# Four ring slots with halved quad loads, and the projections of batch 0 in the last two steps of attention

**Profiler page.** How to read it: one execution, slowest core, us unless ns; L and a number is a source line. 1 busy time by engine, 2 the same in 40 slices (tenths; PEclk the granted TensorE clock), 3 DMA queues, 4 the chain that set the end, 5 groups by cost and what they waited for, 6 DMA issues and landing times.

```text
span 759.9 us, 10792 instructions
## 1 busy us (share of the span) xinstructions
PE 720.2 (95%) x4346; PEld 548.1 (72%) x4346; DVE 311.9 (41%) x507; ACT 226.3 (30%) x364; POOL 264.8 (35%) x240
## 2 busy tenths in 40 slices
PE   3999999999999999997989799989999999999998
PEld 1788888888888888764545456548888888888886
DVE  6521211122135576475767866666312111132111
ACT  4412110021201156514655644573321200121200
POOL 4666640056546366500000200132466520166400
PEclk9999999999999999997989999999999999999999
DMA  7122210022212115857444452010132200031011
GB/s 276 57 83 84 65 47 15 1 68 64 76 56 92 49 43 166 154 184 175 84 85 91 88 115 56 3 44 1 49 104 60 81 27 1 1 110 43 1 55 56
DMA packets 19490, 55.24 MB, mean 73 GB/s; under 512 B 2736, under 2 KB 3248, under 8 KB 17712
## 3 DMA queue, kind: packets, MB, share of 16 engines
q1 hardware_dynamic: 19440, 54.54, 25.3%
HBM read 43.79 MB, written 11.80 MB: 73 GB/s over the span
## 4 chain that ended last, share of the span: by engine, by line
PE 83%; DMA 5%; DVE 3%; ACT 3%; SPq 3%; issue 2%; POOL 1%; ACTq 0%; DVEq 0%
PE ps L1055 23%; PE ps L1057 23%; PE ps L1056 23%; DMA ring<-m_t 4%; PE ps L1294 3%; PE ps L1244 2%; PE ps L1220 2%; ACT probs L712 2%; SPq L440 2%; PE ps L1230 1%; PE ps L1331 1%; SPq L411 1%; DMA x<-x_in 1%; PE ps L1332 1%; PE ps L1338 1%
## 5 line engine op out<-in xcount | busy, mean ns | idle before, releaser
L1055 PE MATMUL ps<-xt_hi,gu_hi 128*128 128x512 f32 x448 | 176.5, 394 | 0.3 <-issue 0.2
L1057 PE MATMUL ps<-xt_lo,gu_hi 128*128 128x512 f32 x448 | 175.1, 391 | 0.0
L1056 PE MATMUL ps<-xt_hi,gu_lo 128*128 128x512 f32 x448 | 174.2, 389 | 0.0
L563 POOL TENSOR_TENSOR act_lo<-act_f,act_hi 128x512 fp32r<-128x512 f32 x56 | 72.8, 1300 | 178.6 <-ACT act_hi L660 178.4
L885 DVE TENSOR_TENSOR act_f<-ps,silu_g 128x512 f32<-128x512 f32 x56 | 38.7, 691 | 225.2 <-PE ps L1057 134.7
L650 ACT ACTIVATE silu_g<-ps 128x512 f32<-128x512 f32 x56 | 33.6, 600 | 300.5 <-PE ps L1057 300.5
L547 POOL TENSOR_TENSOR gu_lo<-raw,gu_hi 128x1024 fp32r<-128x1024 f32 x28 | 69.6, 2484 | 96.6 <-ACT gu_hi L634 58.5
L712 ACT ACTIVATE probs<-ps 128x1024 f32<-128x1024 f32 x80 | 80.3, 1024 | 68.0 <-PE ps L1230 68.0
L1057 PEld LDWEIGHTS ps<-xt_lo,gu_hi 128*128 128x128 f32 x448 | 84.1, 188 | 18.6
L1055 PEld LDWEIGHTS ps<-xt_hi,gu_hi 128*128 128x128 f32 x448 | 84.2, 188 | 18.4 <-issue 1.6
L1056 PEld LDWEIGHTS ps<-xt_hi,gu_lo 128*128 128x128 f32 x448 | 84.1, 188 | 17.7
(11 more groups left out here) (104 smaller groups left out, 898.5 us busy)
## 6 DMA issues: line engine op xcount, KB each, us to landing
raw<-w_gu SPq DMA_DIRECT2D x28, 512.0 KB, 3.2
stacks<-staged SPq DMA_DIRECT2D x32, 256.0 KB
raw<-w_down SPq DMA_DIRECT2D x28, 256.0 KB, 2.6
ring<-stacks SPq DMA_DIRECT2D x16, 288.0 KB
ring<-stacks SPq DMA_DIRECT2D x16, 256.0 KB
raw<-w_qkv SPq DMA_DIRECT2D x6, 512.0 KB, 3.2
ring<-stacks SPq DMA_DIRECT2D x16, 176.0 KB
x<-x_in SPq DMA_DIRECT2D x8, 256.0 KB, 7.6
```

The costliest lines, as they stand in the source:

```text
L563: nc.gpsimd.tensor_tensor(act_los[f][:, slot_of(c), at], act_fs[f][:, n % 2, :], act_his[f][:, slot_of(c), at].bitcast(F32), ALU.subtract) ...
L1055: nc.tensor.matmul(dst, w[0], v[0], start=first, stop=False)
L1056: nc.tensor.matmul(dst, w[1], v[0], start=False, stop=False)
L1057: return nc.tensor.matmul(dst, w[0], v[1], start=False, stop=last)
```

**Starting point.**

- median of 3 runs (lowest to highest): 762.46 us (761.49 to 764.26)
- the profiled execution: its time, its span: 761.64 us, 759.9 us
- TensorE (PE) busy: 720.2 us, 95%
- VectorE, ScalarE, GpSimd busy: 41%, 30%, 35%
- TensorE's waits in 330 to 540 us for shift rows (`ring<-m_t`): 10.8 us in 6 waits, the longest 3.8 us
- window 345 to 360 us: PE busy 10.98 us, granted clock 0.67
- window 375 to 390 us: PE busy 12.56 us, granted clock 0.81
- window 435 to 450 us: PE busy 13.16 us, granted clock 0.89
- window 495 to 510 us (steps 16 and 17): PE busy 12.25 us, ScalarE 13.41 us, granted clock 1.00

**Reference program.**

```python
# ffn:  rmsnorm(x)*ln_w -> silu(gate 1792x512) * up -> down
# attn: q,k,v = split(clip(x @ w_qkv.T, -8, 8)); q,k = layer_norm over 512 each
scores = jnp.einsum('bqhd,bkhd->bhqk', q, k) * scale          # 32 heads of 16
scores = jnp.where(causal, scores + slopes * rel, -jnp.inf)   # ALiBi
attn = jnp.einsum('bhqk,bkhd->bqhd', softmax(scores), v)
attn_out = jnp.einsum('bsd,ed->bse', attn, w_out)

x = x + 0.5 * ffn(layernorm(x))
x = x + attn_out(layernorm(x))
x = x + 0.5 * ffn(layernorm(x))
```

**Modification.** The ring has four slots instead of three. A quad is loaded in two halves of half the bytes, each behind another step's shift rows, one step and a half earlier in terms of need; quad 2 is loaded ahead of the last two `write_staged`, and these now go ahead of the first `load_shift`. The constant rows of the operands are loaded straight into each slot once, and not with every quad. `turn_shift` moves from round 1 to round 0 from step 3 on. The four projections of batch 0 with their additions and norms move to steps 16 and 17 (the first transpose to the end of step 15). ScalarE's copies of four weight pieces go to GpSimd, and the small copy that opens `shift` on VectorE becomes a maximum of two equal operands.

```diff
-RINGS = 3
+RINGS = 4
+AT_AT = {(NG - 1, 4): 0, (NG, 1): 1, (NG, 2): 2, (NG, 4): 3}
+Y_AT = {(NG, 1): 0, (NG, 2): 1, (NG, 3): 2, (NG + 1, 0): 3}
+SCALES_AT = {(NG, 2): 0, (NG, 3): 1, (NG, 4): 2, (NG + 1, 1): 3}
+TURNS_AT = {(NG, 3): 0, (NG, 4): 1, (NG + 1, 0): 2, (NG + 1, 4): 3}
...
+def shift_round(s):
+
+    return None if not 1 <= s <= NG else 1 if s < 3 else 0
...
+            def load_constant(p, e):
+
+                for a, n in ((0, 4), (1, CON_ROWS - 4)):
+                    rows = slice(ROWS * e + 3 * HD, ROWS * e + 3 * HD + n)
+                    sp.dma_start(ring[p][rows, a].rearrange("p t k n -> p (t k n)").bitcast(F32),
+                                 con_rows[2 * p + e, 4 * a:4 * a + n].bitcast(F32)).then_inc(quad_loaded[p], 16)
+
-            def load_quad(Q):
+            def load_quad(Q, e):
 
                 b, i, p = Q // 4, Q % 4, phys_of(Q)
-                if Q == 0:
-                    sp.wait_ge(con_saved, 64)
-                elif Q == 2:
-                    sp.wait_ge(v_done, TILES)
+                if Q in (2, 3):
+                    sp.wait_ge(qk_done, 2 * TILES)
...
                 for t in range(QT):
                     write_staged(t)
-                load_quad(0)
-                load_quad(1)
+                sp.wait_ge(con_saved, 16)
+                for Q in range(2):
+                    for e in range(2):
+                        load_quad(Q, e)
                 write_staged(QT)
                 write_staged(QT + 1)
+                for e in range(2):
+                    load_quad(2, e)
+                write_staged(QT + 2)
+                write_staged(QT + 3)
                 for s in range(1, NG + 1):
                     load_shift(s - 1)
-                    if s == 1:
-                        write_staged(QT + 2)
-                        write_staged(QT + 3)
-                    if s == 2:
-                        load_quad(2)
-                    if s >= 4 and s % 2 == 0 and s // 2 + 1 < QUADS:
-                        load_quad(s // 2 + 1)
+                    if s in (1, 2):
+                        load_quad(3, s - 1)
+                    if s >= 4 and s // 2 + 2 < QUADS:
+                        load_quad(s // 2 + 2, s % 2)
...
-                link(nc.vector.tensor_copy(split[:, :, :, 0, :], m))
+                link(nc.vector.tensor_tensor(split[:, :, :, 0, :], m, m, ALU.max))
...
-                    if i == 1 and 1 <= s <= NG:
+                    if i == shift_round(s) == 1:
                         turn_shift(s - 1)
...
+                    if i == shift_round(s) == 0:
+                        turn_shift(s - 1)
+                    if (s, i) in Y_AT:
+                        project(0, Y_AT[s, i])
                     if i in PV_AT and s >= 2:
                         probs_v(s - 2, PV_AT[i])
-                    if i == NU - 1 and 0 <= s - FIRST_OUT < QT:
-                        attn_turn(0, s - FIRST_OUT)
+                    if (s, i) in AT_AT:
+                        attn_turn(0, AT_AT[s, i])
```

More of the change, by code:

```diff
@@ L59 @@
 QUAD_DMAS = 8 * 16
+FIRST_DMAS = 12 * 16
 WRITES = 4 * 16
@@ L116, in slot_of @@
     return (c + 1) % SLOTS
-FIRST_OUT = GROUPS + 3
 STEPS = range(NG + 2)
@@ L122 @@
 GU_AT = {14: 0, 15: 1}
-TURNS_AT = {(NG, 3): 0, (NG, 4): 1, (NG + 1, 1): 2, (NG + 1, 2): 3}
-LOWS_AT = {(NG, 4): 0, (NG + 1, 1): 1, (NG + 1, 2): 2, (NG + 1, 3): 3}
+AT_AT = {(NG - 1, 4): 0, (NG, 1): 1, (NG, 2): 2, (NG, 4): 3}
+Y_AT = {(NG, 1): 0, (NG, 2): 1, (NG, 3): 2, (NG + 1, 0): 3}
+SCALES_AT = {(NG, 2): 0, (NG, 3): 1, (NG, 4): 2, (NG + 1, 1): 3}
+TURNS_AT = {(NG, 3): 0, (NG, 4): 1, (NG + 1, 0): 2, (NG + 1, 4): 3}
 V_FIRST = 4
@@ L144, in place_units @@
                 taken += 1
-            if i == 1 and 0 <= s - 1 - FIRST_OUT < QT:
-                place(("Y", 0, s - 1 - FIRST_OUT), taken % 3)
+            if (s, i) in Y_AT:
+                place(("Y", 0, Y_AT[s, i]), 1 + taken % 2)
                 taken += 1
     return slot, before, last
+def shift_round(s):
+    return None if not 1 <= s <= NG else 1 if s < 3 else 0
 def segments(parts, first):
@@ L171, in quad_count @@
 def quad_count(Q):
-    return QUAD_DMAS * (Q // RINGS + 1)
+    return FIRST_DMAS + QUAD_DMAS * (Q // RINGS)
 def block_of(G, j):
@@ L246, in build @@
         vext = at(129920, "vext", [P, B, QT, H, VW], F32)
-        ring = [at(offset, f"ring{p}", [P, 2, QT, KC, P], F32R) for p, offset in enumerate((88960, 105344, 147392))]
+        ring = [at(offset, f"ring{p}", [P, 2, QT, KC, P], F32R) for p, offset in enumerate((88960, 105344, 163776, 180160))]
         attns = [at(121728, "attn0", [P, QT, D], F32), at(56192, "attn1", [P, QT, D], F32)]
@@ L255, in build @@
         probs = at(212928, "probs", [P, PROBS, 1024], F32)
-        xt_hi2 = at(163776, "xt_hi2", [P, KC, B * S], F32R)
-        xt_lo2 = at(180160, "xt_lo2", [P, KC, B * S], F32R)
+        xt_hi2 = at(88960, "xt_hi2", [P, KC, B * S], F32R)
+        xt_lo2 = at(105344, "xt_lo2", [P, KC, B * S], F32R)
         gu_hi2 = at(147392, "gu_hi2", [P, 2, 2, KC, P], F32R)
@@ L262, in build @@
         act_f2 = at(125824, "act_f2", [P, 2, 512], F32)
-        act_hi2 = at(88960, "act_hi2", [P, SLOTS, B * S], F32R)
+        act_hi2 = at(163776, "act_hi2", [P, SLOTS, B * S], F32R)
         act_lo2 = at(196544, "act_lo2", [P, SLOTS, B * S], F32R)
@@ L269, in build @@
         xt_his, xt_los, wd_his, wd_los, act_his, act_los, gu_his, gu_los, silu_gs, act_fs = zip(*memory)
-        stacks = nc.dram_tensor("stacks", (B, 2, 8, 40, KC * S), F32R, kind="Internal").ap()
+        con_rows = nc.dram_tensor("con_rows", (8, CON_ROWS, KC * S), F32R, kind="Internal").ap()
+        stacks = nc.dram_tensor("stacks", (B, 2, 8, 2 * HD, KC * S), F32R, kind="Internal").ap()
         ps = persistent.enter_context(nc.psum_tensor("ps", [P, 8, 512], F32))
@@ L424, in load_quad @@
                     sp.wait_ge(written[s], WRITES * (b + 1))
[L425 to L430, removed]
+                for a, to, row, n in ((0, 0, 0, HD), (0, HD, 0, 2 * HD), (1, 0, 0, 2 * HD), (1, 2 * HD, HD, HD)):
+                    rows = slice(ROWS * e + to, ROWS * e + to + n)
+                    sp.dma_start(ring[p][rows, a].rearrange("p t k n -> p (t k n)").bitcast(F32),
+                                 stacks[b, a, 2 * i + e, row:row + n].bitcast(F32)).then_inc(quad_loaded[p], 16)
+                if b == 0:
+                    load_constant(p, e)
             def load_shift(G):
@@ L470, in _ @@
                     sp.dma_start(raw[:, t - 1, 0:n], source).then_inc(raw_loaded[t - 1], 16)
[L471 to L474, removed]
+            sp.dma_start(con_rows.bitcast(F32), con).then_inc(con_saved, 16)
             sp.dma_start(wb[:, :, :], qk_norm).then_inc(wb_loaded, 16)
@@ L547, in split_low, with split_both @@
                 nc.gpsimd.tensor_tensor(lo, v, hi.bitcast(F32), ALU.subtract).then_inc(piece_lo, 1)
+            def split_both(p):
+                n = piece_no[p]
+                v, hi, _ = piece_views(p)
+                pool.wait_ge(raw_loaded[n % RAW], 16 * (n // RAW + 1))
+                nc.gpsimd.tensor_copy(hi, v).then_inc(piece_hi, 1)
+                split_low(p)
             def first_half(b):
@@ L610, in _ @@
                 if s in WO_AT:
-                    split_low(WO_PIECES[WO_AT[s]])
+                    if WO_AT[s] == 0:
+                        for n in range(QT):
+                            pool.wait_ge(written[n], WRITES * B)
+                    split_both(WO_PIECES[WO_AT[s]])
                 if s in GU_AT:
-                    split_low(("gu", 1, GU_AT[s]))
+                    if GU_AT[s] == 0:
+                        pool.wait_ge(v_done, TILES)
+                    split_both(("gu", 1, GU_AT[s]))
             norm_tile(2, 3)
@@ L743, in _ @@
                         exp(s - 2, i)
-                    if i == 1 and 1 <= s <= NG:
-                        take_shift(s - 1)
                     if i == 0 and s >= 3:
                         take_output(s - 3)
-                    if i == NU - 1 and 0 <= s - FIRST_OUT < QT:
-                        attn_high(0, s - FIRST_OUT)
-                    if (s, i) == (NG, 2):
-                        scale_tile(1, 0)
-                    if (s, i) in TURNS_AT:
[L753 to L762, removed]
+                    if i == shift_round(s):
+                        take_shift(s - 1)
+                    if (s, i) in AT_AT:
+                        attn_high(0, AT_AT[s, i])
+                    if (s, i) in SCALES_AT:
+                        scale_tile(1, SCALES_AT[s, i])
+                    if (s, i) in TURNS_AT:
+                        turn_high(2, TURNS_AT[s, i])
             take_output(NG - 1)
@@ L1015, in _ @@
                         take_v(V_AT[s, i])
-                    if i == 1 and 0 <= s - 1 - FIRST_OUT < QT:
-                        attn_added(0, s - 1 - FIRST_OUT)
+                    if (s, i) in Y_AT:
+                        attn_added(0, Y_AT[s, i])
+                    if s >= NG and (s, i) in AT_AT:
```

(33 more changed lines are left out.)

**Effect.** New time over old: 1.0217, so slower.

The changed kernel takes 779.54 us (median of 4 runs, 777.87 to 781.03) against 763.03 us for the kernel before on the same chip: a ratio of 1.0217 (95% interval 1.0187 to 1.0247), 16.5 us slower. The profiled executions differ by 17.3 us (spans 777.2 and 759.9 us), which is what the following accounts for.

What follows compares the result with a forecast made beforehand. TensorE was taken to set the end, losing time in attention on shift rows still in flight. Terms -11 - 2 - 1.5 + 11 = -3.5 us gave 759 us, between 749 and 769 us.

Steps and rivals of the forecast that it cites:

- The start: Opening of attention: first shift rows wait behind writes and quad 2, landing near 354 us; net +11 us.
- The prediction's own other side: Start of attention: writes and quad drain one after the other, rows land near 362 us, costing 19 us; time 767 us.
- The middle: Attention steps 3 to 12: smaller shift-load delays, more slack and the spare slot remove most of 12.6 us waits; about -11 us.
- the steps with a projection: Attention steps holding a projection: some waits on VectorE disappear too, another -2 us.
- The last two steps: Steps 16 and 17: moved projections find some idle time, TensorE being busy 12.25 of 15 us; -1 to -2 us.

**Why the prediction was wrong.**

The prediction was 759 us, 3.5 us faster, within 749 to 769 us; the kernel took 779.5 us, 16.5 us slower. The main cause is the order of SyncE's queue at the start of attention: quad 2 and the last eight stack writes, 3.7 MB, now go ahead of the first shift rows. These were issued at 355.4 us instead of 334.1 us and landed at 365.1 us, and TensorE stood for 22.3 us. By step 3 the changed kernel was 20.35 us behind, and the smoother middle gave back only half of that. With the queue's old order put back it was about 2 us behind at the same point.

- **The start: the right mechanism, and the term that was mis-sized most.** The prediction let the first shift rows wait for the quad and the writes, put their landing near 354 us and the net loss at 11 us; they landed at 365.1 us, and the loss was 20.35 us. Three sizes were too small. The last eight writes took 13.5 us to issue behind quad 2, not the 8.2 us that they took alone (the 8.5 us of the quad lay inside the 5 to 10 us given for it). The shift rows then took 2.7 us to issue, which was not counted, and 7.5 us to land, not 4.45 us. The prediction's own other side, both drained one after the other with a landing near 362 us and 19 us lost, is close to what happened.

- **What stands ahead of the shift rows holds them up, quad or writes.** With only quad 2 put behind them, step 2 opened 9.8 us earlier than in the changed kernel; with the writes put behind them too, 20.9 us earlier. But with both put back the time fell only from 779.0 to 774.8 us (8.1 us in the profiled executions, of which this one was its kernel's fastest), since the third shift rows then stood behind 1.7 MB and took 10.3 us to land. The Trainium skill, page "DMA: Bandwidth & Descriptors", section "Two DMAs through the same engine are not ordered", says that descriptors within one queue of a DMA engine start in order. By that rule small transfers start only behind what was issued before them, and the traces agree: in the kernel before, shift rows that followed a whole quad landed 10.3 to 11.0 us after the quad's last load had been issued, whether they were themselves issued 1.8 or 4.7 us behind it. With quad 2 moved behind the first shift rows, alone or together with the writes, it was 12.2 to 14.2 us. What is ahead is not told by its bytes alone: the same eight writes stood just ahead of the second shift rows in the kernel before, and these landed in 4.45 us.

- **The middle: the right mechanism, somewhat too large.** The waits behind whole quads went away, and every step took 8.79 us. Predicted were -11 us for steps 3 to 12 and -2 us for the steps with a projection. With the projections left in the middle, steps 3 to 12 took 82.4 us against 91.9 us, -9.5 us, and steps 12 to 15 another 0.6 us less: together 118.7 against 128.8 us, -10.1 us. The prediction took the waits of steps 3 to 12 for 12.6 us, as 91.9 us less nine steps of 8.8 us. But these nine steps hold the projection of step 12, 3.3 us of TensorE's own work, so that only 9.3 us were waits and the lower clock behind them.

- **The last two steps: wrong in sign, small.** The projections were said to find idle time there, -1.5 us. Moving them took 13.2 us out of the middle (four steps of 8.79 us instead of 12.1 us) and cost 15.8 us at the end: +2.6 us. TensorE's idle time there did not shrink, it grew from 3.2 us with the projections in the middle to 5.0 us. The chain of waits of the changed kernel runs through the addition, the statistics and the norm behind the last projection (513.9 to 517.2 us), and an output transpose waited 1.5 us for at_lo; that the longer chain is the whole of the 2.6 us is argued, not shown.

- **The second feed-forward block: left out of the sum.** With the fourth ring slot this block's operands lie elsewhere in SBUF (the moving operand `xt_hi2` at 88,960 bytes instead of 163,776), and the prediction has no term for it. A unit of 24 products went from 5.44 to 5.60 us, +5.0 us for the block. With operands of this block 1,088 bytes higher, and nothing else changed, it was 5.44 us again, and the kernel took 773.7 us.

The sum as measured: +20.35 - 10.1 - 0.6 + 2.6 + 5.0 = 17.3 us; the -0.6 us is the end of attention with the projections left in the middle, 21.25 against 21.8 us. Of the 20.8 us by which the predicted -3.5 us missed it, the start is 9.35 us, the second block 5.0 us, the projections 4.1 us and the middle 2.3 us. The granted clock was nearly the same, 0.98 on average in the changed kernel and 0.987 before, so it asks for no term of its own; what it costs behind a wait is inside the terms above. With quad 2 behind the first shift rows, the projections back in the middle and the operands 1,088 bytes higher, all three together, the kernel took 766.9 us, 2.7 us over the kernel before beside it.

Hidden in the term of the start is a cost of the new way of loading: the first scores of group 0 began 2.5 us later (323.4 against 320.9 us), after a wait of 4.2 us instead of 1.7 us, and the first row maxima were turned 4.1 us later. In the changed kernel this did not move the opening of step 2, which hung on the queue. With the queue's order put back it showed, and the first row maxima were turned at 336.4 us against 333.5 us in the kernel before.

**What to carry to other kernels.**

Before an order of DMAs is changed, add up the bytes that will be queued ahead of the smallest and most urgent one at its issue; an earlier load helps only if it doesn't pass in front of a transfer on which the bound engine stands, and moving it behind one urgent transfer may put it before the next. Work that is moved within a nearly saturated engine isn't hidden at the new place: here 13.2 us of projections cost 15.8 us where they joined a chain of several engines. And before a mean time per step is read as waiting, take out the work that only some of the steps hold. When a change moves tiles in SBUF, compare the period of the steady loops that read them: here it shifted by 3% with no wait to show it.

**What the runs showed of the hardware.**

Back-to-back float32r products of 128x128 by 128x512 took between 226.7 and 233.3 ns from start to start at a granted clock of 1.00, and moving operands by 1,088 bytes was enough to go from one to the other. (A unit's time divided by its 24 products.) Remainders modulo 4,096 bytes of the start addresses:

| run | weights | moving operand | a unit of 24 | one product |
|---|---|---|---|---|
| before, second block | 4,032 | 4,032 | 5.44 us | 226.7 ns |
| changed, second block | 4,032 | 2,944 | 5.60 us | 233.3 ns |
| operands 1,088 bytes higher | 4,032 | 4,032 | 5.44 us | 226.7 ns |
| all, first block | 2,944 | 4,032 | 5.49 us | 228.8 ns |

The down projections, 21 products a tile, changed too: 4.85 us before, 4.90 us in the changed kernel, 4.81 us with the shift. Which bits of the address decide is open, since no run varied them one by one. The Trainium skill, page "TensorE: Matmul & The Clock Gate", section "Wait — 56ns, not 53.3ns?", gives 215.7 ns from start to start for 512 columns at full clock. Here it was 11 to 18 ns more, and the measurement decides.

The shift-row DMAs, four of 4 KB each, took 3.7 us to land at the shortest that the chains of waits show, and up to 10.3 us behind 1.7 MB. What stood ahead set their landing, and not their own issue. In the kernel before, two quads on SyncE's timeline, and the landings behind them in the chain of waits:

```profile
390.04 3.13 SPq L429 DMA_DIRECT2D ring<-stacks  x8
...
429.04 4.46 SPq L429 DMA_DIRECT2D ring<-stacks  x8
```

```profile
399.83 3.73 DMA ring<-m_t
...
437.26 7.24 DMA ring<-m_t
```

The last of the four shift-row DMAs took 3.7 us in the one case and 7.2 us in the other, but both landed about as long after the last load of the quad was issued: 403.56 - 393.17 = 10.4 us and 444.50 - 433.50 = 11.0 us.

After TensorE's 22.3 us of standing still the granted clock stayed at 1.2 GHz well into the following work: the window from 360 to 375 us had 0.60 on average, although TensorE was busy again from 365.1 us on. The 4.2 us before the first scores of group 0 did it too: among the twelve products behind them seven started 0.43 us apart instead of 0.23 us (granted clock 0.57 from 324 to 328 us), and the twelve took 4.5 us instead of 2.95 us. The Trainium skill, page "TensorE: Matmul & The Clock Gate", section "What's actually happening", says that the gate halves the clock by default and that activity releases it. By that rule a wait costs more than its length, and the traces agree: 1.6 us more behind the wait of 4.2 us, and behind that of 22.3 us about 1 us. There it took 15.2 us from the opening of step 2 to the transpose of step 3, and eight rounds at the later pace of 8.79 us for five are 14.1 us.
